# Layer norm to projection: tokens turned as fp32, the fp16 split taken from PSUM, replication by DMA, and new program orders

## The chip, the cores and the metric

One core of a Trainium2 chip runs the whole kernel in one launch. The metric is device time in microseconds (us), as the median of several executions. The engines are TensorE (PE, with its weight loads as PEld), VectorE (DVE), ScalarE (ACT), GpSimd (POOL) and SyncE (SP), which here issues every DMA.

## The reference

The input is 32 images of 56x56 pixels with 32 channels. Each passes three residual stages:

```
x = x + conv3x3(sign(batchnorm(groupnorm(x))), sign(W) * mean|W|)
t = tokens of x                                  # 3136 tokens of 32 channels
n = layernorm(t)
q, k = elu(n Wq + bq) + 1, elu(n Wk + bk) + 1;  v = n Wv + bv      # 16 heads of 32
t = t + dense( linear attention of q, k, v, with cos/sin position weights )
n = layernorm(t)
p = softmax(n Wr + br); the two largest, renormalised
t = t + sum over those two experts of p_e * (n W_e + b_e)          # 8 experts
```

The statistics of group norm and batch norm run over all images first. After that the images are independent.

## The kernel before

A prologue (about 100 us) loads constants and reads all images once for the statistics. Then a software pipeline runs over the images. An image is cut into 7 tiles of 4 groups of 112 tokens ("slots", 28 of them). The work on an image is cut into steps with short names. Each step has a part on one or several engines, tied by semaphores: the instruction that produces increments one, the engine that consumes waits on it. Each engine executes its own list strictly in order, so an engine that waits at one step delays everything behind it.

The steps that matter here, with the image they handle left out:

- XT, CV: turn the input, binarise it (VectorE, `nat`), shift it by DMA (`shifted`), convolve.
- XC, SM1, PN1: center, sum the squares (VectorE), and on GpSimd the power -0.5 and the product `xn`, the normalised tokens of layer norm 1. SM2, PN2 are the same for layer norm 2.
- XH1, PL1, ZT (layer norm 1) and XH2, PL2, ZU (layer norm 2): the way from `xn` to `z1` and `z2`, the stationary or moving operand of the projections. The operand has 128 rows: 32 channels as fp16 high part, 32 as fp16 low part, and both again. XH (L700, ScalarE) rounds `xn` to fp16 into `parts`, PL (L799, GpSimd) subtracts to get the low part, ZT/ZU (L564, TensorE) turns `parts` by 60 fp16 transposes per layer norm (in two halves) into PSUM, and ScalarE (L707) copies each half to `z1` or `z2`.
- K (L572, L712, L987), KX (L581), Q (L597, L717, L993): projections on TensorE, exponential on ScalarE into `ebuf`, the elu on VectorE.
- DN, SU, RC, RL, R, RP, NM, T2: the denominator, its reciprocal, the product with q, the numerator and the residual. R multiplies on VectorE, RP on GpSimd (L811).
- LG, RT, GT: router logits from `z2`, top two on VectorE in seven small steps, gates on GpSimd. F: expert outputs on TensorE, weighting on VectorE (L1077), sums on GpSimd. OUT: residual and store.

PSUM has three two-bank slots for the large steps (the ring) and one bank for the others. TensorE's order gives out the slots; a slot is given on when the step that read it has incremented the semaphore that the table `READ` names.

The order on each engine comes from one table of times, `schedule()`, in units of a fourteenth of the distance between two images, plus a shift per engine and kind of step (`SHIFTS`). `iteration` sorts the steps of all images in flight by these times; the loop body holds two images. The times only set orders; nothing in them is waited for.

SP's list has, per image, 8 loads of `xt` (XT), 4 shifts (CV) and 8 stores (OUT).

Of the kernel before, what the change touches and what calls it, by code (L numbers as in the profile page):

```python
# [114 lines left out]
def schedule():  # L137

    s = []

    def add(kind, times):
        s.extend((t, kind, n) for n, t in enumerate(times))

    add("XT", [-24.14, -23.34])
    add("PN1", [-17.31])
    add("CS", [-14.79, -11.79])
    add("CV", [-14.45, -13.54])
    add("SM1", [-11.44])
    add("XC", [-10.93])
    add("XH1", [-8.16])  # L150
    add("PL1", [-7.75])
# [1 line left out]
    add("K", [-4.38, -3.66, -2.55, -1.21, 0.54, 0.91, 1.06, 1.88, 2.79, 3.86, 3.98, 4.74, 5.56, 5.92])
    add("KX", [-3.23, -1.67, -0.88, 0.05, 0.97, 2.10, 2.91, 3.87, 4.15, 4.57, 4.89, 6.46, 6.67, 7.34])
    add("Q", [2.98, 3.91, 4.65, 4.95, 5.62, 6.62, 7.16, 8.31, 9.88, 10.38, 10.52, 12.26, 13.90, 14.65])
    add("KT", [6.21])
    add("G", [8.50, 8.82])
    add("RC", [9.77, 15.03])
    add("DN", [10.15, 10.35, 10.44, 10.49, 14.98, 15.34, 15.49, 15.52])
    add("SU", [11.02, 16.18])  # L160
    add("RL", [12.26, 17.24])
    add("RP", [13.08, 14.28, 14.98, 16.29, 17.59, 20.72, 21.54])
    add("R", [13.68, 14.39, 14.83, 15.67, 18.34, 19.18, 23.61])
    add("TB", [13.86])
    add("NM", [14.84, 17.25, 19.11, 19.90, 22.22, 22.79, 26.05])
    add("T2", [20.74, 23.54, 23.69, 26.93])
    add("PL2", [24.89])
    add("S2", [24.98, 25.01, 26.93, 29.27])
    add("PN2", [26.23])
    add("SM2", [28.77])  # L170
    add("XH2", [30.71])
    add("ZU", [32.28, 32.83])
    add("LG", [33.34])
    add("RT", [33.55, 33.84, 34.99, 35.32, 36.13, 36.23, 36.52])
    add("F", [36.72, 37.24, 37.85, 38.49, 39.59, 41.30, 43.82])
    add("GT", [38.21])
    add("OUT", [48.76])
    return sorted(s)
# [19 lines left out]
def iteration(engine, i):  # L198

    shift = SHIFTS[engine]  # L200
    steps = sorted((t + shift.get(kind, 0), t, kind, n) for t, kind, n in SCHEDULE)
    out = []
    for t, t0, kind, n in steps:
        d = int(t // PERIOD)
        out.append((t - PERIOD * d, t0, kind, i - d, n))
    return [(kind, m, n) for _, _, kind, m, n in sorted(out) if 0 <= m < B]
# [53 lines left out]
def build(nc, x, gamma, beta, conv_taps, conv_rows, wq, wk, wv, wd, wd_b, we, eyec, eyem, mean4, pair, dsum, sel,  # L260
          p2c, tabdc, tabnc, tabkc, firstc, validc, out):
    ctx = ExitStack()
    with ctx:
# [232 lines left out]
        def _(pe):  # L496
# [31 lines left out]
            def step(kind, m, n, rd):  # L528
# [27 lines left out]
                elif kind in ("ZT", "ZU"):  # L556
                    ln = kind == "ZU"
                    pe.wait_ge(parts_made[ln], m.at(1, 1))
                    pe.wait_ge(eye16_made, 1)
                    of = o.bitcast(F16)  # L560
# [571 lines left out]
```

## Time and profile before

| | |
|---|---|
| median of 3 executions | 2692.53 us (2686.22 to 2696.71) |
| the profiled execution, span from first to last instruction | 2691.5 us |
| TensorE busy in it | 2363.6 us (88%) |
| VectorE busy | 2278.2 us (85%) |
| ScalarE busy | 1743.1 us (65%) |
| GpSimd busy | 1865.1 us (69%) |

The profiled span and the median differ by 1.0 us, so sums made against the one hold for the other. The page cuts the span into 40 slices; TensorE and VectorE are 90% busy or a little more from the sixth slice to the third from last. Before that lies the prologue and the filling of the pipeline, behind it the draining. A view by source line gives the durations of one instruction, a view by time the neighbours of one instruction and what it waited for.

### The profile page before, as it was taken

How to read it: one execution, taken by the hardware profiler on the slowest of the kernel's cores; microseconds unless marked ns; L12 is line 12 of the kernel's file. 1: busy time of each engine (PE TensorE's matmuls, PEld its weight loads, DVE VectorE, ACT ScalarE, POOL GpSimd, SP SyncE). 2: the span in 40 equal slices, each digit the busy share in tenths (PEclk: the TensorE clock that was granted, in tenths of full speed). 3: DMA queues.
4: the chain of work that ended last, by engine and by line, in shares of the span. 5: the costliest groups of instructions: out<-in, count | busy, mean ns of one | idle time of the engine just before them, and what ended most of it. 6: DMA issues, size and time to landing. Idle time of an engine off the chain costs nothing.

```text
span 2691.5 us, 57490 instructions
## 1 busy us (share of the span) xinstructions
PE 2363.6 (88%) x19300; PEld 1162.4 (43%) x19300; DVE 2278.2 (85%) x2849; ACT 1743.1 (65%) x2821; POOL 1865.1 (69%) x1479
## 2 busy tenths in 40 slices
PE   3479999999999999998999999899898999999972
PEld 3324444444444444444444444444444444444442
DVE  4457999898998989898898989999898989999973
ACT  0167777676776767666776767777676767777630
POOL 0124777777777777776777777777777777777677
PEclk7589999999999999999999999999999999999995
DMA  9200000000000000000000000000000000000000
GB/s 261 34 13 10 11 16 17 10 8 17 17 17 17 17 17 5 14 17 17 17 16 17 6 12 17 17 17 16 18 12 7 16 17 17 17 11 7 7 7 12
DMA packets 235817, 55.16 MB, mean 20 GB/s; under 512 B 229648, under 2 KB 230528, under 8 KB 235360
## 3 DMA queue, kind: packets, MB, share of 16 engines
q1 hardware_dynamic: 235488, 50.96, 9.4%
q8 instruction: 184, 3.01, 0.5%
q14 instruction: 145, 1.19, 0.2%
HBM read 31.19 MB, written 12.85 MB: 16 GB/s over the span
## 4 chain that ended last, share of the span: by engine, by line
PE 41%; DVE 32%; issue 17%; ACT 5%; POOL 2%; DMA 1%; DVEq 1%; SPq 1%; ACTq 0%; POOLq 0%
PE ps L606 7%; DVE kbuf L987 7%; PE ps L581 6%; DVE qbuf L993 5%; PE ps L572 4%; PE ps L623 4%; PE ps L597 3%; PE ps L564 3%; DVE route L1052 3%; PE ps L657 3%; PE ps L632 3%; DVE prod L1077 2%; DVE rs L1010 2%; ACT ebuf L717 2%; PE ps L645 2%
## 5 line engine op out<-in xcount | busy, mean ns | idle before, releaser
L712 ACT ACTIVATE ebuf<-ps,small 112x1024 f32<-112x1024 f32 x448 | 498.5, 1113 | 279.0 <-PE ps L572 242.0
L987 DVE SCALAR_TENSOR_TENSOR kbuf<-ps,ebuf 112x1024 f32<-112x1024 f32 x448 | 542.7, 1211 | 113.1 <-ACT ebuf L712 110.1
L811 POOL TENSOR_TENSOR qbuf<-spread_r,qbuf 128x896 f32<-128x896 f32 x224 | 473.9, 2116 | 179.4 <-ACT spread_r L747 179.3
L993 DVE SCALAR_TENSOR_TENSOR qbuf<-ps,ebuf 128x896 f32<-128x896 f32 x448 | 485.8, 1084 | 84.5 <-ACT ebuf L717 62.6
L717 ACT ACTIVATE ebuf<-ps,small 128x896 f32<-128x896 f32 x448 | 451.4, 1008 | 122.8 <-PE ps L597 71.1
L581 PE MATMUL ps<-kbuf,xcs 112*64 112x512 f32 x1792 | 488.8, 624 | 39.1 <-issue 32.7
L789 POOL TENSOR_TENSOR rstd<-varr,power 112x28 f32<-112x28 f32 x64 | 307.2, 4800 | 183.1 <-DVE varr L977 179.5
L632 PE MATMUL ps<-qbuf,gmat 128*64 128x224 f32 x3584 | 387.5, 358 | 39.4 <-DVE pbuf L1021 35.9
L840 POOL TENSOR_TENSOR prod<-prod 112x512 f32<-112x512 f32 x224 | 285.7, 1276 | 103.0 <-DVE prod L1077 103.0
L747 ACT ACTIVATE spread_r<-ps 128x896 f32<-128x896 f32 x224 | 205.5, 917 | 171.1 <-PE ps L623 162.0
L632 PEld LDWEIGHTS ps<-qbuf,gmat 128*64 128x64 f32 x3584 | 237.0, 137 | 157.0 <-DVE pbuf L1021 44.0
L1077 DVE TENSOR_TENSOR prod<-ps,gate 112x1024 f32<-112x1024 f32 x224 | 269.6, 1215 | 32.8 <-POOL gate L830 17.7
L572 PE MATMUL ps<-wk,z 128*112 128x512 f16 x896 | 281.7, 397 | 10.0 <-DVE qbuf L993 3.4
L623 PE MATMUL ps<-rs,sel 128*128 128x448 f16 x896 | 249.0, 367 | 44.1 <-issue 36.5
L1015 DVE TENSOR_TENSOR qbuf<-ps,qbuf 128x896 f32<-128x896 f32 x224 | 242.1, 1081 | 24.4 <-PE ps L623 24.4
L597 PE MATMUL ps<-z,wq 128*128 128x448 f16 x896 | 248.3, 359 | 14.8 <-DVE kbuf L987 7.5
L606 PE MATMUL ps<-qbuf,dmat 128*32 128x448 f32 x1792 | 226.4, 550 | 1.9 <-DVE pbuf L1021 1.7
L799 POOL TENSOR_TENSOR parts<-xn,parts 112x896 f16<-112x896 f32 x64 | 121.1, 1892 | 117.5 <-ACT parts L700 117.5
L707 ACT ACTIVATE z<-ps 128x1568 f16<-128x1568 f16 x128 | 188.9, 1476 | 9.9 <-PE ps L564 9.8
L843 POOL TENSOR_TENSOR prod<-prod 112x256 f32<-112x256 f32 x224 | 164.6, 735 | 17.6
L581 PEld LDWEIGHTS ps<-kbuf,xcs 112*64 112x64 f32 x1792 | 89.4, 136 | 199.9 <-issue 187.5
L623 PEld LDWEIGHTS ps<-rs,sel 128*128 128x128 f16 x896 | 59.7, 99 | 240.0 <-issue 212.4
(133 smaller groups left out, 3530.2 us busy)
## 6 DMA issues: line engine op xcount, KB each, us to landing
qbuf<-in_x SPq DMA_DIRECT2D x8, 1568.0 KB, 11.6
xt<-in_x SPq DMA_DIRECT2D x256, 49.0 KB
out<-ffn SPq DMA_DIRECT2D x256, 49.0 KB
shifted<-nat SPq DMA_DIRECT2D x128, 52.6 KB, 5.0
qbuf<-in_sel SPq DMA_DIRECT2D x1, 1024.0 KB, 11.8
tabn<-in_tabnc SPq DMA_DIRECT2D x1, 784.0 KB, 13.5
p<-in_p2c SPq DMA_DIRECT2D x1, 528.0 KB, 10.4
tabd<-in_tabdc SPq DMA_DIRECT2D x1, 448.0 KB, 11.0
```

The source lines that it names most:

```text
L572: mm = pe.matmul(o[0:PT, k, :], z1[:, m.par, PT * s:PT * s + PT], wk16[:, :], start=True, stop=True)
L581: mm = pe.matmul(kt_bank[64 * k:64 * k + 64, :], xcs[:, 2 * n + k, :, :].rearrange("p a c -> p (a c)"), kbuf[:, n % 2, DH * k:DH * k + DH] ...
L597: mm = pe.matmul(o[:, k, 0:G * PT], wq16[:, 128 * (k0 + k):128 * (k0 + k) + 128], z1[:, m.par, G * PT * j:G * PT * (j + 1)], start=True, s ...
L606: mm = pe.matmul(o[32 * j:32 * j + 32, 0:HW4], dmat[:, m.par, c, :, :].rearrange("p a h -> p (a h)"), qbuf[:, c, 4 * h + j, :], start=(c = ...
L623: mm = pe.matmul(o[:, k, 0:HW4], sel16[:, 128 * a:128 * a + 128], rs[:, j // 4, :], start=True, stop=True)
L632: mm = pe.matmul(o[64 * v:64 * v + 64, 0:2 * PT].rearrange("p (a t) -> p a t", a=2), gmat[:, m.par, c, :, :].rearrange("p a o -> p (a o)") ...
L712: act.activation(ebuf[0:PT, 0, :].rearrange("p (a b) -> p a b", a=2), o[0:PT, :, :], ACT.Exp, bias=minus_one[0:PT, :]).then_inc(kexp_made, 1)
L717: act.activation(ebuf[:, 1, 0:2 * G * PT].rearrange("p (a b) -> p a b", a=2), o[:, :, 0:G * PT], ACT.Exp, bias=minus_one).then_inc(qexp_ma ...
L811: nc.gpsimd.tensor_tensor(qbuf[:, 2:4, n, :], spread_r[:, :, :], qbuf[:, 2:4, n, :], ALU.mult)\
L987: v.scalar_tensor_tensor(kbuf[:, n % 2, :].rearrange("p (a b) -> p a b", a=2), o[0:PT, :, :], 1.0, ebuf[0:PT, 0, :].rearrange("p (a b) -> ...
L993: v.scalar_tensor_tensor(qbuf[:, k0:k0 + 2, j, :], o[:, :, 0:G * PT], 1.0, ebuf[:, 1, 0:2 * G * PT].rearrange("p (a b) -> p a b", a=2), AL ...
L1077: v.tensor_tensor(prod[:, n % 2, :, :].rearrange("p s (e c) -> p (s e) c", c=C), o[0:PT, :, :].rearrange("p k (s c) -> p (k s) c", c=C), g ...
```

## The change

The way from `xn` to `z` is rebuilt, and the orders of all engines are new.

1. XH and PL are gone, with `parts`. ZT/ZU on TensorE now turns `xn` itself, as fp32: per layer norm 7 transposes (4 in the first half, 3 in the second), each of a whole tile of 4 slots, 128 rows in PSUM.
2. ScalarE rounds each half from PSUM to the fp16 high part `zhl[:, 0]`; VectorE subtracts it from PSUM into the fp16 low part `zhl[:, 1]` and then frees the slot.
3. SP waits for both halves and issues 16 DMAs of 32 partitions x 784 elements (49 KB) per layer norm: four groups, four copies. They write `z1` or `z2`, which are now laid out by group, tile, token.
4. K's first step and LG wait on TensorE for all 16 DMAs of their layer norm.
5. `schedule()` and `SHIFTS` give way to `ORDER`, a table of its own for each engine.

```diff
-    add("ZT", [-6.30, -2.45])
...
-SCHEDULE = schedule()
-SHIFTS = {
...
+ORDER = {
+    "tensor": {
...
+        "ZU": [29.53, 30.25],
...
 def iteration(engine, i):
-    shift = SHIFTS[engine]
-    steps = sorted((t + shift.get(kind, 0), t, kind, n) for t, kind, n in SCHEDULE)
+    for kind, times in ORDER[engine].items():
+        for n, t in enumerate(times):
...
@@ sync, step @@
+                if kind in ("ZT", "ZU") and n == 0:
+                    ln = kind == "ZU"
+                    sp.wait_ge(zlow_made[ln], m.at(2, 2))
+                    for r in range(4):
+                        for g in range(G):
+                            dst = z2[32 * r:32 * r + 32, g] if ln else z1[32 * r:32 * r + 32, m.par, g]
+                            sp.dma_start(dst.rearrange("p j t -> p (j t)"),
+                                         zhl[ln][32 * g:32 * g + 32, r % 2, :]).then_inc(z_in[ln], 16)
@@ tensor, ZT and ZU @@
-                    pe.wait_ge(parts_made[ln], m.at(1, 1))
-                    for k in range(14):
-                        for q, w in (((0, 32), (32, 32), (64, 32), (96, 32)) if k == 0 else ((0, 64), (64, 64))):
-                            mm = pe.matmul(of[q:q + w, ...], parts[ln][:, 14 * n + k, ...], eye16, is_transpose=True, ...)
+                    pe.wait_ge(xn_made[ln], m.at(1, 1))
+                    for j in range(4 * n, 4 * n + HALF[n]):
+                        mm = pe.transpose(o[:, 0, PT * (j % 4):PT * (j % 4) + PT], xn[ln][:, 4 * j:4 * j + 4, :], eye)
@@ tensor, K (LG the same with z_in[1]) @@
-                    pe.wait_ge(z_made[0], m.at(2, n // 7 + 1))
+                    pe.wait_ge(z_in[0], m.at(256, 256))
@@ scalar @@
-                elif kind in ("XH1", "XH2"):
-                    act.activation(parts[ln][:, :, 0:C], xn[ln][:, :, :], ACT.Copy).then_inc(high_made[ln], 1)
@@ scalar, ZT and ZU @@
-                    act.activation(dst.rearrange(...), o.bitcast(F16)[:, :, 0:7 * PT], ACT.Copy).then_inc(z_made[ln], 1)
+                    act.activation(zhl[ln][:, 0, a:b], o[:, 0, 0:b - a], ACT.Copy).then_inc(high_made[ln], 1)
@@ gpsimd @@
-                elif kind in ("PL1", "PL2"):
-                    nc.gpsimd.tensor_tensor(parts[ln][:, :, C:2 * C], xn, parts[ln][:, :, 0:C], ALU.subtract)
@@ vector, ZT and ZU @@
+                    v.tensor_tensor(zhl[ln][:, 1, a:b], o[:, 0, 0:b - a], zhl[ln][:, 0, a:b], ALU.subtract)
```

Three places of the orders follow, all from the loop body. SP's list, from one image's shifts to the next image's loads; `out_0<-ffn` are the stores of OUT, and the row repeats eight times. Before:

```order
L483 DMA shifted<-nat 32x29x29 x4
L485 REGISTER_ALU
L489 ISA
L489 DMA out_0<-ffn 28x7x64
...
L470 ISA
L470 DMA xt<-in_x 28x7x64
```

And after the change, where `z2<-zhl2` is ZU of the image before, and `z1<-zhl1` is ZT of an image three further on:

```order
L482 DMA z2<-zhl2 32x784 x16
L485 REGISTER_ALU
L489 ISA
L489 DMA out_0<-ffn 28x7x64
...
L482 DMA z1<-zhl1 32x784 x16
L470 REGISTER_ALU
L475 DMA shifted<-nat 32x29x29 x4
```

The 16 DMAs of ZT stand behind the stores, and the shifts, which stood ahead of the stores, stand behind both.

VectorE's list from K5 to DN; `kbuf` is K, `qbuf<-ps,qbuf` is R, `prod` is F, `dcs` is DN. Before:

```order
L987 SCALAR_TENSOR_TENSOR kbuf<-ps,ebuf 112x1024
L985 REGISTER_ALU
L987 SCALAR_TENSOR_TENSOR kbuf<-ps,ebuf 112x1024
L998 REGISTER_ALU
L422 REGISTER_ALU
L1002 TENSOR_TENSOR dcs<-ps,tabd 96x448
```

After:

```order
L975 SCALAR_TENSOR_TENSOR kbuf<-ps,ebuf 112x1024
L1002 ISA
L1003 TENSOR_TENSOR qbuf<-ps,qbuf 128x2x448
L973 REGISTER_ALU
L975 SCALAR_TENSOR_TENSOR kbuf<-ps,ebuf 112x1024
L1060 REGISTER_ALU
L414 ISA
L1065 TENSOR_TENSOR prod<-ps,gate 112x1024
L986 REGISTER_ALU
L414 ISA
L990 TENSOR_TENSOR dcs<-ps,tabd 96x448
```

K5 and K6 followed each other directly; now an R stands between them, and an F ahead of DN. No two K are neighbours in the new list.

TensorE's list where ZU stands; `wk16` is K, `kbuf,xcs` is KX, `sel16` is R or RP, `dcs` is SU. Before:

```order
L572 MATMUL ps<-wk16,z1 112x512 x2
L581 MATMUL ps<-kbuf,xcs 64x512 x2
L534 REGISTER_ALU
L558 REGISTER_ALU
L564 MATMUL ps<-eye16,parts2 32x112 x4
L564 MATMUL ps<-eye16,parts2 64x112 x26
L534 REGISTER_ALU
L623 MATMUL ps<-rs,sel16 128x448 x2
```

After:

```order
L567 MATMUL ps<-wk16,z1 112x512 x2
L576 MATMUL ps<-kbuf,xcs 64x512 x2
L534 REGISTER_ALU
L558 ISA
L560 MATMUL ps<-eye_center,xn2 128x112 x4
L534 REGISTER_ALU
L609 MATMUL ps<-dcs,dsum_sb 64x224 x2
L534 REGISTER_ALU
L618 MATMUL ps<-rs,sel16 128x448 x2
```

ZU has moved forward in the image's distance: it stood behind K10 and KX8 of a later image, and stands now behind that image's K7 and KX5, ahead of SU.

## Rows read from the trace of the kernel before

**Rows 1.** The page's first part: span, busy time of each engine.
```profile
span 2691.5 us, 57490 instructions
PE 2363.6 (88%) x19300; PEld 1162.4 (43%) x19300; DVE 2278.2 (85%) x2849; ACT 1743.1 (65%) x2821; POOL 1865.1 (69%) x1479
```
**Rows 2.** Line L974, once per image: durations ns, first and last start.
```profile
L974 DVE TENSOR_REDUCE ssum<-sq x32: 1073/1076/1086, 125.4 to 2458.8; 112x28 f32<-112x896 f32 x32
```
**Rows 3.** One stretch: length, busy PE, PEld, DVE, ACT, POOL, clock, DMA share, GB/s.
```profile
400.00:2300.00 1900.00, 1757.04 (x14492) 847.10 (x14494) 1699.50 (x2051) 1325.42 (x2141) 1422.91 (x1130) 0.99 0.08 15
```
**Rows 4.** VectorE's waits in that stretch: us in total, times, longest.
```profile
DVE kbuf L987 <- ACT ebuf L712: 63.6, 81, 1.8
DVE qbuf L993 <- ACT ebuf L717: 41.6, 60, 1.5
DVE nat L958 <- PE ps L539: 24.1, 24, 1.0
```
**Rows 5.** Order of time, one image, ScalarE and VectorE: start, duration, idle before.
```profile
1310.07 1.49 ACT L707 ACTIVATE z<-ps 128x1568 f16<-128x1568 f16 x1
...
1312.48 1.09 DVE L993 SCALAR_TENSOR_TENSOR qbuf<-ps,ebuf 128x896 f32<-128x896 f32 x1 [1.47 <-ACT ebuf L717]
...
1365.19 1.23 DVE L987 SCALAR_TENSOR_TENSOR kbuf<-ps,ebuf 112x1024 f32<-112x1024 f32 x1 [1.72 <-ACT ebuf L712]
```
**Rows 6.** Order of time, TensorE: two groups of transposes, each with its successor.
```profile
1300.28 0.60 PE L539 MATMUL ps<-eye_center,xt 112*128 112x112 f32 x4 [0.91 <-DVE pbuf L1021]
1300.71 0.60 PE L572 MATMUL ps<-wk,z 128*112 128x512 f16 x2
...
1308.28 0.99 PE L564 MATMUL ps<-eye,parts 112*32 112x112 f16 x30
1309.11 1.03 PE L581 MATMUL ps<-kbuf,xcs 112*64 112x512 f32 x4
```
**Rows 7.** Groups by line and shape: count, busy us, mean ns, idle before.
```profile
L707 ACT ACTIVATE z<-ps 128x1568 f16<-128x1568 f16 x128 | 188.9, 1476 | 9.9 <-PE ps L564 9.8
...
L799 POOL TENSOR_TENSOR parts<-xn,parts 112x896 f16<-112x896 f32 x64 | 121.1, 1892 | 117.5 <-ACT parts L700 117.5
...
L700 ACT ACTIVATE parts<-xn 112x896 f16<-112x896 f32 x64 | 60.7, 949 | 27.9 <-POOL xn L793 27.9
...
L686 ACT ACTIVATE xres<-ps,small 128x448 f32<-128x448 f32 x32 | 20.1, 628 | 8.3 <-DVE nat L958 8.3
```
**Rows 8.** Two lines of VectorE's two-input operations: ns minimum, median, maximum.
```profile
L1002 DVE TENSOR_TENSOR dcs<-ps,tabd x64: 607/613/621, 195.9 to 2591.6; 128x448 f32<-128x448 f32 x32, 96x448 f32<-96x448 f32 x32
...
L1010 DVE TENSOR_TENSOR rs<-den,r_high x128: 384/829/2797, 200.8 to 2599.1; 64x224 f16<-64x224 f32 x128
```
**Rows 9.** Order of time on SP: first start, duration of the group, DMAs in it.
```profile
2.63 0.43 SPq L438 DMA_DIRECT2D small<-in_beta  x1
...
1308.61 3.43 SPq L483 DMA_DIRECT2D shifted<-nat  x4
1314.16 3.88 SPq L489 DMA_DIRECT2D out<-ffn  x8
```
**Rows 10.** DMA issues: count, KB each, median us from issue to landing.
```profile
shifted<-nat SPq DMA_DIRECT2D x128, 52.6 KB, 5.0
...
small<-in_gamma SPq DMA_DIRECT2D x1, 0.5 KB, 2.0
```
**Rows 11.** Groups by line and shape, as rows 7: steps between producer and user.
```profile
L987 DVE SCALAR_TENSOR_TENSOR kbuf<-ps,ebuf 112x1024 f32<-112x1024 f32 x448 | 542.7, 1211 | 113.1 <-ACT ebuf L712 110.1
...
L789 POOL TENSOR_TENSOR rstd<-varr,power 112x28 f32<-112x28 f32 x64 | 307.2, 4800 | 183.1 <-DVE varr L977 179.5
...
L806 POOL TENSOR_TENSOR xcs<-xn,tabk 112x448 f32<-112x448 f32 x128 | 117.8, 943 | 0.0
...
L793 POOL TENSOR_TENSOR xn<-xc,rstd 112x868 f32<-112x868 f32 x64 | 105.7, 1651 | 7.1 <-POOL rstd L789 4.1
...
L834 POOL TENSOR_TENSOR ffn<-ffn,t 112x896 f32<-112x896 f32 x32 | 66.6, 2082 | 0.2
```

More of the change, by code:

```diff
@@ L134 @@
 MISC = ("XT", "CV", "DN", "SU", "NM", "T2")
[L137 to L151, printed above, removed]
-    add("ZT", [-6.30, -2.45])
[L153 to L178, printed above, removed]
-SCHEDULE = schedule()
-SHIFTS = {
-    "tensor": {},
[8 rows of a table removed]
+ORDER = {
+    "tensor": {
[17 rows of a table added]
+    },
+    "vector": {
[17 rows of a table added]
+    },
+    "scalar": {
[15 rows of a table added]
+    },
+    "gpsimd": {
+        "F": [36.50, 36.53, 37.45, 39.74, 39.75, 42.92, 43.62],
+        "PN2": [29.03],
+        "RP": [12.84, 15.28, 15.78, 16.42, 17.76, 18.46, 21.18],
+        "PN1": [-11.38],
+        "CS": [-11.36, -3.38],
+        "OUT": [45.32],
+        "T2": [18.02, 21.36, 22.75, 26.09],
+        "GT": [32.56],
+    },
+    "sync": {
+        "XT": [-41.70],
+        "ZU": [20.02],
+        "OUT": [34.22],
+        "ZT": [-19.50],
+        "CV": [-28.62],
+    },
 }
@@ L198, in iteration @@
 def iteration(engine, i):
-    shift = SHIFTS[engine]
-    steps = sorted((t + shift.get(kind, 0), t, kind, n) for t, kind, n in SCHEDULE)
     out = []
[L203 to L206, printed above, removed]
+    for kind, times in ORDER[engine].items():
+        for n, t in enumerate(times):
+            d = int(t // PERIOD)
+            out.append((t - PERIOD * d, kind, i - d, n))
+    return [(kind, m, n) for _, kind, m, n in sorted(out) if 0 <= m < B]
 ITERATIONS = range(-3, B + 3)
@@ L305, in build @@
         xn = [sb(f"xn{k}", [PT, SLOTS, C]) for k in (1, 2)]
-        parts = [sb(f"parts{k}", [PT, SLOTS, 2 * C], F16) for k in (1, 2)]
+        zhl = [sb(f"zhl{k}", [128, 2, PATCHES], F16) for k in (1, 2)]
         ssum = [sb(f"ssum{k}", [PT, SLOTS]) for k in (1, 2)]
@@ L367, in build @@
         pe_pre = sem("pe_pre")
-        eye16_made = sem("eye16_made")
         dve_pre = sem("dve_pre")
@@ L388, in build @@
         high_made = [sem(f"high_made{k}") for k in (1, 2)]
-        parts_made = [sem(f"parts_made{k}") for k in (1, 2)]
-        z_made = [sem(f"z_made{k}") for k in (1, 2)]
+        zlow_made = [sem(f"zlow_made{k}") for k in (1, 2)]
+        z_in = [sem(f"z_in{k}") for k in (1, 2)]
         xcs_made = sem("xcs_made")
@@ L557, in step @@
                     ln = kind == "ZU"
[L558 to L566 removed]
+                    pe.wait_ge(xn_made[ln], m.at(1, 1))
+                    for j in range(4 * n, 4 * n + HALF[n]):
+                        mm = pe.transpose(o[:, 0, PT * (j % 4):PT * (j % 4) + PT],
+                                          xn[ln][:, 4 * j:4 * j + 4, :].rearrange("p s c -> p (s c)"), eye[0:PT, 0:PT])
                     mm.then_inc(ring_full, 1)
                 elif kind == "K":
[L569 removed]
+                    pe.wait_ge(z_in[0], m.at(256, 256))
                     for k in range(2):
                         s = 2 * n + k
[L572 removed]
+                        mm = pe.matmul(o[0:PT, k, :], z1[:, m.par, s % G, s // G, :], wk16[:, :], start=True, stop=True)
                     mm.then_inc(ring_full, 1)
@@ L596, in step @@
                     for k in range(2):
-                        mm = pe.matmul(o[:, k, 0:G * PT], wq16[:, 128 * (k0 + k):128 * (k0 + k) + 128],
-                                       z1[:, m.par, G * PT * j:G * PT * (j + 1)], start=True, stop=True)
+                        mm = pe.matmul(o[:, k, 0:G * PT].rearrange("p (g t) -> p g t", g=G), wq16[:, 128 * (k0 + k):128 * (k0 + k) + 128],
+                                       z1[:, m.par, :, j, :], start=True, stop=True)
                     mm.then_inc(ring_full, 1)
@@ L703, in step @@
                     act.wait_ge(ring_full, no + 1)
-                    if ln and n == 0:
-                        wait(act, prod_made, m.at(7))
-                    dst = (z2 if ln else z1[:, m.par, :])[:, 14 * PT * n:14 * PT * (n + 1)]
-                    act.activation(dst.rearrange("p (a b) -> p a b", a=2), o.bitcast(F16)[:, :, 0:7 * PT], ACT.Copy)\
-                        .then_inc(z_made[ln], 1)
+                    wait(act, z_in[ln], m.at(256))
+                    a, b = COL[n]
+                    act.activation(zhl[ln][:, 0, a:b], o[:, 0, 0:b - a], ACT.Copy).then_inc(high_made[ln], 1)
                 elif kind == "K":
@@ L791, in step @@
                     pool.wait_ge(rstd_made[ln], m.at(1, 1))
-                    wait(pool, high_made[ln], m.at(1))
+                    wait(pool, high_made[ln], m.at(2))
                     nc.gpsimd.tensor_tensor(xn[ln][:, :, 0:C - 1], xc[ln][:, :, 0:C - 1],
```

29 lines of the change are left out of this document (11 added, 18 removed), and 56 rows, old and new, of tables (ORDER, SHIFTS).

## The prediction

> **What bounds the kernel now.** I read the first part of the page [rows 1]: TensorE 88% and VectorE 85% of the span, the others below 70%. Neither is full, so the question is what the steady distance between two images is made of. The line of the row sum of layer norm 1 runs once per image [rows 2]; from its first to its last start 2458.8 - 125.4 = 2333.4 us pass for 31 distances, 75.27 us each. The rest of the span, 125.4 ahead and 2691.5 - 2458.8 = 232.7 behind, is prologue, filling and draining: 358.1 us. So the span is 358.1 + 31 p, with p = 75.27.
>
> Next a stretch wholly inside the steady part [rows 3]: 1900 us are 25.24 distances, so per image TensorE is busy 69.6 us, VectorE 67.3, ScalarE 52.5 and GpSimd 56.4. The granted clock there is 0.99 of the higher level, 2.4 GHz, so the clock is not the matter. VectorE is idle 75.27 - 67.3 = 8.0 us per image, TensorE 5.7. What ends VectorE's waits there [rows 4]: the exponentials of K and Q on ScalarE, 63.6 + 41.6 = 105.2 us or 4.2 per image, and TensorE's input transposes, 24.1 or 1.0 per image. ScalarE is the latecomer although it is only 70% busy, because it is late at certain places. Two of them in one image [rows 5]: at 1312.48 VectorE has waited 1.47 for an exponential of Q that stood behind the 1.49 us copy to `z` begun at 1310.07; at 1365.19 VectorE waits 1.72 for the second of two K in a row, whose exponential cannot begin before the first K has let `ebuf` go. The reader should see two nearly full engines in step with each other and small waits, not one wall.
>
> **The change part by part.** Per image, two layer norms.
>
> TensorE: a half of the old transposes holds the engine from 1308.28 to 1309.11 [rows 6], 0.83 us; four halves, 3.3 us. The new ones have the shape of the input transposes: four take 1300.71 - 1300.28 = 0.43 us, three by proportion 0.32, and twice that is 1.5. TensorE falls by 1.8 to 67.8.
>
> ScalarE [rows 7]: four copies of 1.476 and two roundings of 0.949 go, 7.8 us. Two roundings of 128x448 come, at 0.628 (same shape, from PSUM), and two of three quarters, 0.47: 2.2. ScalarE falls by 5.6 to 46.9.
>
> GpSimd [rows 7]: two low parts of 1.892 go, 3.8 us, to 52.6.
>
> VectorE gains four subtractions. No such one is in the trace; two rows bound it [rows 8]. One reads PSUM and SBUF at the same size: 0.613 us, between 0.607 and 0.621 in all 64. The other does the same arithmetic (fp32 less its fp16 high part) on half the elements with both operands in SBUF, and takes 0.384 alone, 0.829 in the median and 2.797 at most. The new one has its operands as the first. I take 0.61 and, for three quarters, 0.46, less some 0.1 each that neighbours overlap: 1.9 us per image, with 1.5 and, if all four met what the second row's median meets (0.45 each), 3.7 as ends. VectorE: 69.2.
>
> The Trainium skill (SBUF — State Buffer, "Who interferes with whom") says that a VectorE instruction with two SBUF inputs is blocked by a GpSimd instruction that reads SBUF, and one with a single SBUF input is not. The two rows look like this, steady against 384 to 2797 ns; by the rule the four cost 1.9 us, and without it up to 3.7, or 56 us over 31 images.
>
> The second row also shows a stall that the change can shorten: (0.829 - 0.384) x 4 per image is 1.8 us for this line alone. The low parts that go are 121.1 of GpSimd's 1865.1 busy us, 6.5%, so I count 0.4 us per image with the routing lines, which have the same operands; nothing to 1.8 are the ends.
>
> Waits: of the 4.2 us behind ScalarE the two places above make 3.2. The copy of 1.49 becomes 0.63 or less, and no two K follow each other in the new list. I take 2.6 of the 4.2 as gone, since a new list also brings places of its own. TensorE's 1.8 us are worth 0.6 of what VectorE waits for it. Ends: nothing, and all 5.2. So p = 67.3 + 1.9 - 0.4 + 8.0 - 2.6 - 0.6 = 73.6.
>
> DMA: 32 more per image. In SP's list ZU, the stores, ZT and the shifts now follow each other, and each waits for its producer. Behind ZU's wait stand the stores, whose sum GpSimd makes later than ZU's low part, and ZT, made later still, so nothing that is ready stands behind a wait except the shifts. The price of one issue is bounded [rows 9] by a small constant load, 0.43, and by the shifts (29 short runs per partition), 3.43 / 4 = 0.86; the stores, of the same size as the new ones, are 3.88 / 8 = 0.49. I take 0.49, since one run of 1568 bytes per partition is a simpler pattern than either; 16 take 7.8 us. Landing [rows 10]: 2.0 for a small load, 5.0 for the shifts; I take 2.0. So z is there 9.8 us after its low part, at worst 13.8 + 5.0 = 18.8.
>
> The cover [rows 11]: from ZU's second low part to LG VectorE has four K at 1.21, five Q or R at 1.09 [rows 5], RL (two of 0.83) and the row sum, 1.08: 13.0 us; the short steps between them make up for overlaps. Margin 3 us. For ZT the stores come first: from the row sum GpSimd needs 4.80 + 1.65 + 2 x 0.94 + 2.08 = 10.4 us to the sum to be stored, SP 3.9 for the stores and then 9.8: 24.1. VectorE's list from the row sum to K0 has five K, eight Q, three R and three F of about K's length, 21.6 us, and some thirty short ones that make it 27 to 28; TensorE must be 2 us earlier, 25 to 26. Margin 1 to 2 us, growing by every wait in between. The shifts come behind ZT, so they land 24.1 + 3.4 + 5.0 - 2.0 = 30.5 us after the row sum; CV stands a whole stretch behind K0 in TensorE's list, behind K3, so they stay covered. So I count the DMAs at nothing in the steady part. While the pipeline fills and drains there is less to hide them: the old way from `xn` to z was 0.95 + 1.89 + 0.83 + two copies of 1.48, 6.6 us; the new one is a transpose group, a rounding and two subtractions, 0.43 + 0.63 + 0.61 + 0.46, and 9.8, together 11.9. That is 5 us at each end, 10 in all (ends 0 and 25).
>
> Sum: 358.1 + 31 x 73.6 + 10 = 2650 us, against a span of 2691.5 that is 1.0 below the median of 2692.53.
>
> **The rivals.**
>
> A: the load only changes sides. TensorE and VectorE together are 136.9 us before and 137.0 after; if the engines stay coupled as they are and the new lists bring as many waits as the old, p stays at 75.2 to 75.6 and the time is 358 + 31 x 75.4 + 10 = 2705. For it: the waits are spread over many lines [rows 4], the longest no more than 2 us. Against it: VectorE's largest waits name an engine that loses 5.6 us.
>
> B: z comes late. The place is TensorE's wait at LG (and at K0 behind the stores); it decides from 16 issues at 0.69 us with a landing of 2.0, where the 13 us of cover end. At the upper ends, 18.8, LG is 5.8 us late and, as TensorE stands still in order, so is all behind it: p = 79.4, 358 + 31 x 79.4 + 10 = 2829. At 0.75 us it is one us late, 2680. For it: the shifts, which are the only SBUF to SBUF copies in the trace, cost 0.86 and 5.0 [rows 9, 10]. Against it: the new ones have one run per partition instead of 29, and the stores of equal size are at 0.49.
>
> The Trainium skill (DMA: Bandwidth & Descriptors, "Rules for kernel authors" and the anatomy of one DMA) speaks against the change here: transfers under 64 KB are mostly overhead and should be merged, with about 2.0 us fixed for each. Paid one after another that would be 32 us for 16, 19 more than the cover. An estimate by that page is then p = 92.6 and 3239 us. The trace disagrees so far: the four shifts are issued within 3.43 us and each lands 5.0 after its own issue, so their fixed parts overlap. I give this form 0.02 of B's chance.
>
> C: the new lists do more than I count: all 5.2 us of waits go and the stall of two-SBUF operations falls by its 1.8. p = 67.3 + 1.9 - 1.8 + 2.8 = 70.2 is below what TensorE with 67.8 and its own gaps would follow; I take 71: 2569. For it: every engine has a list of its own now. Against it: TensorE's slack is then 3.2 us, little more than half of 5.7.
>
> **How the numbers follow.** My forecast has 0.50, with p from 72.7 to 74.7 and 2620 to 2685 as its own range; A 0.20, B 0.14, C 0.16. What a measurement of this kernel can tell from no change is about 0.5%, 13.5 us: 2679 to 2706. Faster: nearly all of the forecast, C, and a little of A and B, 0.64. Within: the forecast's upper edge and half of A, 0.14. Slower: the rest of A and most of B, 0.22. The range for 8 in 10 goes from 2560 (C) to 2760 (the milder half of B).
>
> **What would show it.** Right: the distance of row sums near 73.6; VectorE's waits for `ebuf` at about 1.6 us per image instead of 4.2; subtractions steady at 0.61 and 0.46; TensorE never waiting for the `z` DMAs; issues of about 0.49. Wrong: LG's or K's first matmul ended by a DMA (B); VectorE's idle time back at 8 us under other names, above all its own low part behind GpSimd's 4.80 + 1.65 us for layer norm 2, which now ends only some 2 us ahead of it (A); subtractions with a spread.

## The result and the profile after

The changed kernel takes 2605.85 us (median; 2601.92 to 2612.77) against 2691.34 for the kernel before: a ratio of 0.969, 95% interval [0.967, 0.972], 85.5 us less. The profiled execution has a span of 2606.6. The first lines of its page answer to [rows 1]:

```profile
span 2606.6 us, 51821 instructions
PE 2302.2 (88%) x15908; PEld 1110.7 (43%) x15908; DVE 2190.3 (84%) x2976; ACT 1559.9 (60%) x2757; POOL 1733.6 (67%) x1415
...
PE 57%; DVE 21%; issue 11%; POOL 3%; ACT 3%; DMA 2%; SPq 2%; DVEq 0%; ACTq 0%; POOLq 0%
```

The last row is the chain of work that ended last, by engine. In the page of before it reads TensorE 41%, VectorE 32%. The line of the row sum answers to [rows 2], and the same stretch to [rows 3]:

```profile
L957 DVE TENSOR_REDUCE ssum<-sq x32: 1076/1086/1089, 127.0 to 2373.5; 112x28 f32<-112x896 f32 x32
```
```profile
400.00:2300.00 1900.00, 1794.47 (x12541) 848.22 (x12539) 1705.31 (x2251) 1244.97 (x2213) 1385.91 (x1135) 0.99 0.20 37
```

So p = (2373.5 - 127.0) / 31 = 72.47 where it was 75.27, and the rest of the span is 360.1 where it was 358.1. The 2.80 us less per image are the whole gain. The stretch holds 26.22 images: per image TensorE is busy 68.4 us, VectorE 65.0, ScalarE 47.5, GpSimd 52.9.

VectorE has 72 us of new subtractions and yet 88 us less of busy time. The groups by line (count, busy us, mean ns) show where that comes from. These are the operations that stood long behind GpSimd, first after, then before:

```profile
L998 DVE TENSOR_TENSOR rs<-den,r_high 64x224 f16<-64x224 f32 x128 | 56.2, 439 | 3.1 <-ACT r_high L728 0.2
...
L1040 DVE TENSOR_TENSOR route<-route,first 112x224 f32<-112x224 f32 x64 | 25.3, 396 | 0.1
L1036 DVE TENSOR_TENSOR route<-route,rmax 112x224 f32<-112x224 f32 x64 | 25.1, 392 | 2.2
```
```profile
L1010 DVE TENSOR_TENSOR rs<-den,r_high 64x224 f16<-64x224 f32 x128 | 124.9, 976 | 3.4 <-ACT r_high L739 0.5
L1052 DVE TENSOR_TENSOR route<-route,first 112x224 f32<-112x224 f32 x64 | 76.3, 1192 | 1.2
L1048 DVE TENSOR_TENSOR route<-route,rmax 112x224 f32<-112x224 f32 x64 | 61.7, 964 | 2.2
```

RL (the low part of the reciprocal, the first row of each) and the two routing lines fall from 262.9 to 106.6 us, though nothing in them was changed. The reader should compare the means with the shortest times, 384 for RL [rows 8] and 391 for the routing lines. Here is the slower of the two before with its minimum, median and maximum (ns), and one operation in order of time (start, duration) with the GpSimd product that runs at the same time:

```profile
L1052 DVE TENSOR_TENSOR route<-route,first x64: 391/394/2199, 304.6 to 2660.5; 112x224 f32<-112x224 f32 x64
...
1011.44 2.19 DVE L1052 TENSOR_TENSOR route<-route,first 112x224 f32<-112x224 f32 x1
...
1011.30 2.08 POOL L811 TENSOR_TENSOR qbuf<-spread_r,qbuf 128x896 f32<-128x896 f32 x1 [0.31 <-ACT spread_r L747]
```

Before, more than half of RL's operations are stalled (median 829). Of the routing lines, in the images read in order of time, the first of an image's two operations takes 0.39 us and the second is long, so their medians (394 and 393) show nothing; the long one here ends 0.25 us behind the GpSimd product that was running when it began. After, hardly any of these operations is stalled.

What such a stall did is seen in the order of time of the kernel before, on VectorE, GpSimd and TensorE (start, duration, idle before):

```profile
1058.93 1.92 DVE L1010 TENSOR_TENSOR rs<-den,r_high 64x224 f16<-64x224 f32 x2
1060.88 1.09 DVE L993 SCALAR_TENSOR_TENSOR qbuf<-ps,ebuf 128x896 f32<-128x896 f32 x1
1061.89 0.38 DVE L1021 TENSOR_TENSOR pbuf<-ps,tabn 128x224 f32<-128x224 f32 x1
...
1058.48 1.28 POOL L840 TENSOR_TENSOR prod<-prod 112x512 f32<-112x512 f32 x1
1059.85 0.76 POOL L843 TENSOR_TENSOR prod<-prod 112x256 f32<-112x256 f32 x1
...
1060.95 0.54 PE L623 MATMUL ps<-rs,sel 128*128 128x448 f16 x2 [0.34 <-issue]
1062.40 0.60 PE L539 MATMUL ps<-eye_center,xt 112*128 112x112 f32 x4 [0.91 <-DVE pbuf L1021]
```

The pair of RL takes 1.92 us beside GpSimd's products. TensorE's R matmul, which needs its result, starts 0.1 us after its end; and the product `pbuf` behind it on VectorE is late, for which TensorE's input transposes wait 0.91 us. After, the pair that stands clear of GpSimd takes 0.79:

```profile
1336.31 0.79 DVE L998 TENSOR_TENSOR rs<-den,r_high 64x224 f16<-64x224 f32 x2
...
1337.22 2.09 POOL L795 TENSOR_TENSOR qbuf<-spread_r,qbuf 128x896 f32<-128x896 f32 x1 [4.16 <-ACT spread_r L736]
```

TensorE's waits in the stretch (us in total, times, longest), before and after:

```profile
PE ps L581 <- issue: 32.7, 12, 3.2
PE ps L623 <- issue: 30.3, 49, 0.9
PE ps L632 <- DVE pbuf L1021: 27.1, 24, 1.2
PE ps L539 <- DVE pbuf L1021: 21.9, 24, 0.9
```
```profile
PE ps L618 <- issue: 36.1, 12, 3.2
PE ps L567 <- DVE qbuf L981: 24.6, 25, 1.0
PE ps L618 <- DVE kbuf L975: 12.7, 26, 0.5
```

The waits for `pbuf` (1.9 us per image) and at R (1.2) are gone; those for `qbuf` and `kbuf` rise from 1.0 to 1.7. The 12 stops of some 3 us "for nothing that the profile shows" are in both; e10 shows what they go with. VectorE's side, answering to [rows 4]:

```profile
DVE kbuf L975 <- ACT ebuf L701: 63.7, 89, 1.8
DVE qbuf L1003 <- PE ps L618: 29.2, 12, 2.8
...
DVE qbuf L981 <- ACT ebuf L706: 5.0, 26, 0.2
```

It waits 2.6 us per image for exponentials where it was 4.2. The whole gain is Q's, from 1.6 to 0.2; K's wait is 2.4 where it was 2.5. For TensorE's matmuls at R it waits 1.1 where it was 0.7, and its idle time is 7.4 where it was 7.9. The transfers: 16 issues take 10.59 to 11.03 us, 0.66 to 0.69 each, and land in 1.9.

```profile
1335.12 10.59 SPq L482 DMA_DIRECT2D z<-zhl  x16
1354.22 11.03 SPq L482 DMA_DIRECT2D z<-zhl  x16
```

The second group is layer norm 1's: its last transfer lands at 1354.22 + 11.03 + 1.9 = 1367.2, and TensorE comes to K0 without a wait 1.6 us later. The first group is layer norm 2's and lands at 1335.12 + 10.59 + 1.9 = 1347.6; LG begins 0.9 us later (start, duration):

```profile
1348.52 1.56 PE L646 MATMUL ps<-we,z 128*112 128x8 f16 x28
...
1368.76 0.59 PE L567 MATMUL ps<-wk,z 128*112 128x512 f16 x2
```

### The profile page after: what moved, and what is told of

Same layout as the page of the kernel before. It is cut to its first block, busy times and chain, and to the rows that moved or that the text cites. A ratio compares the mean times of both kernels' runs of the same rounds, so it can differ in the third digit from the quotient of the medians.

```text
span 2606.6 us, 51821 instructions
## 1 busy us (share of the span) xinstructions
PE 2302.2 (88%) x15908; PEld 1110.7 (43%) x15908; DVE 2190.3 (84%) x2976; ACT 1559.9 (60%) x2757; POOL 1733.6 (67%) x1415
## 4 chain that ended last, share of the span: by engine, by line
PE 57%; DVE 21%; issue 11%; POOL 3%; ACT 3%; DMA 2%; SPq 2%; DVEq 0%; ACTq 0%; POOLq 0%
PE ps L576 11%; PE ps L627 9%; PE ps L567 6%; PE ps L601 6%; DVE qbuf L981 6%; PE ps L618 5%; PE ps L592 4%; DVE kbuf L975 4%; PE ps L652 3%; DVE rs L998 2%; PE ps L553 2%; PE ps L646 2%; PE ps L560 2%; PE ps L640 2%; DMA qbuf<-in_x 2%
## 5 line engine op out<-in xcount | busy, mean ns | idle before, releaser
L795 POOL TENSOR_TENSOR qbuf<-spread_r,qbuf 128x896 f32<-128x896 f32 x224 | 468.6, 2092 | 354.5 <-ACT spread_r L736 354.5
L975 DVE SCALAR_TENSOR_TENSOR kbuf<-ps,ebuf 112x1024 f32<-112x1024 f32 x448 | 544.3, 1215 | 106.6 <-ACT ebuf L701 103.0
L576 PE MATMUL ps<-kbuf,xcs 112*64 112x512 f32 x1792 | 482.9, 617 | 6.8 <-DVE kbuf L975 6.2
L567 PE MATMUL ps<-wk,z 128*112 128x512 f16 x896 | 287.7, 404 | 61.0 <-DVE qbuf L981 33.6
L1065 DVE TENSOR_TENSOR prod<-ps,gate 112x1024 f32<-112x1024 f32 x224 | 272.8, 1220 | 34.8 <-PE ps L652 19.2
L601 PE MATMUL ps<-qbuf,dmat 128*32 128x448 f32 x1792 | 237.1, 569 | 1.1 <-DVE pbuf L1009 1.1
L567 PEld LDWEIGHTS ps<-wk,z 128*112 128x112 f16 x896 | 90.3, 131 | 267.4 <-issue 99.7
L652 PE MATMUL ps<-we,z 128*112 128x256 f16 x896 | 148.0, 291 | 22.3 <-DVE prod L1065 10.2
L576 PEld LDWEIGHTS ps<-kbuf,xcs 112*64 112x64 f32 x1792 | 96.3, 136 | 148.9 <-issue 96.2
```

The costliest lines, as they stand in the source:

```text
L567: mm = pe.matmul(o[0:PT, k, :], z1[:, m.par, s % G, s // G, :], wk16[:, :], start=True, stop=True)
L576: mm = pe.matmul(kt_bank[64 * k:64 * k + 64, :], xcs[:, 2 * n + k, :, :].rearrange("p a c -> p (a c)"), kbuf[:, n % 2, DH * k:DH * k + DH] ...
L601: mm = pe.matmul(o[32 * j:32 * j + 32, 0:HW4], dmat[:, m.par, c, :, :].rearrange("p a h -> p (a h)"), qbuf[:, c, 4 * h + j, :], start=(c = ...
L795: nc.gpsimd.tensor_tensor(qbuf[:, 2:4, n, :], spread_r[:, :, :], qbuf[:, 2:4, n, :], ALU.mult)\
L975: v.scalar_tensor_tensor(kbuf[:, n % 2, :].rearrange("p (a b) -> p a b", a=2), o[0:PT, :, :], 1.0, ebuf[0:PT, 0, :].rearrange("p (a b) -> ...
```

## The experiments

The ratio given is to the kernel before, with its interval; "to the changed kernel" is by medians. The changed kernel's four executions lie between 2601.92 and 2612.77, so differences to it of less than some 10 us are hardly told from nothing; the kernel before, taken again beside each group of experiments, had medians of 2692.5, 2691.9 and 2689.2. TensorE's account per image, worked out for every run from its row sum and its stretch, is what the verdicts rest on in the end:

```
                          time    p      TensorE busy + idle
before                    2691.3  75.27  69.6 + 5.7
after                     2605.9  72.47  68.4 + 4.0
e1  new path, old lists   2848.5  79.61  70.2 + 9.4
e2  old path, new lists   2808.2  79.29  71.4 + 7.9
e3  fillers at routing    2684.2  74.76  68.5 + 6.2
e4  fillers elsewhere     2715.2  75.63  69.5 + 6.1
e6  DMAs doubled          3258.9  91.62  72.7 + 19.0
e7  transposes doubled    2677.2  74.66  69.5 + 5.2
e8  variance on ScalarE   2607.5  72.42  68.6 + 3.8
e9  subtractions cut      2597.6  72.19  68.0 + 4.2
e10 loop of four          2573.6  71.43  68.2 + 3.2
e11 before, transposes+   2699.3  75.38  70.6 + 4.8
e12 before without RL     2614.6  72.85  69.2 + 3.7
e13 after without RL      2600.5  72.29  68.4 + 3.9
```

**Each half of the change alone (e1, e2).** e1 is the changed kernel with the old lists, the turned tokens at places of their own and SP's list the new one:

```
-ORDER = { ... }
+ORDER = old_order()      # SCHEDULE + SHIFTS of before without XH, PL; ZT at -8.31, -8.04, ZU at 29.53, 30.25
```

> The new path from the normalised tokens to z, under the old orders; only ZT and ZU (with no old place that fits) and SyncE's list stand where the new table has them. Theory O (the new orders make the gain): the distance between images stays at 74.5 to 76 us, ratio to the kernel before 0.99 to 1.01, and VectorE's two-SBUF-operand lines (routing L1036, L1040, and RL L998 by the changed kernel's numbers) still stall by 4 us or more per image. Theory P (the path makes it: TensorE 1.2 to 1.8 us shorter, ScalarE 5.6): 72.5 to 73.5 us, ratio 0.970 to 0.980, whatever these lines do.

Measured 2848.53, ratio 1.059 [1.057, 1.061]. e2 is the kernel before with the new lists; the roundings, low parts and old transposes got places that I chose (PL2 right behind PN2):

```
+        "XH2": [28.69], "XH1": [-9.50],       # scalar; ZU 30.015, 30.055, ZT -7.57, -7.40
+        "PL2": [29.30], "PL1": [-10.65],      # gpsimd
```

> The old path (rounding and low part on ScalarE and GpSimd, 60 fp16 transposes, two copies, no z DMAs) under the new orders; XH, PL, ZT and ZU are put where their producers allow it. Theory O: 72.5 to 74 us between images, ratio 0.97 to 0.98, the stalls of the routing lines mostly gone as in the changed kernel. Theory P: 75 to 76.5 us, ratio 0.995 to 1.015, since TensorE has its 1.2 to 1.8 us back and ScalarE its copies.

Measured 2808.21, ratio 1.043 [1.041, 1.045]. Both mixtures are slower than both kernels, which neither theory had. As measures of path and lists they fail, since in each the odd steps stand at places found by hand. The stalls still say something, RL in e1 and then in e2:

```profile
L1001 DVE TENSOR_TENSOR rs<-den,r_high 64x224 f16<-64x224 f32 x128 | 115.5, 903 | 14.6 <-ACT r_high L731 12.7
```
```profile
L1068 DVE TENSOR_TENSOR route<-route,first 112x224 f32<-112x224 f32 x64 | 82.6, 1291 | 1.1
L1026 DVE TENSOR_TENSOR rs<-den,r_high 64x224 f16<-64x224 f32 x128 | 52.8, 413 | 3.0 <-ACT r_high L755 0.2
```

RL is stalled with the old lists and free with the new ones, whatever the path. The routing lines are stalled in both: in e1, whose rows are not shown here, they have means of 535 and 1067 ns. What the path and the lists are worth apart is therefore not shown.

**Stalls put back (e3, e4).** Four GpSimd products of 112x448 more per image, in e3 two behind T2 0 and two behind RP 5, beside the routing; in e4 all four behind RP 2:

```
+                    wait(pool, fill_sem, m.at(4, base + k))
+                    nc.gpsimd.tensor_tensor(fillbuf[:, :], tabn[0:PT, 0:2, :]..., tabd[0:PT, 0, 0:448], ALU.mult)
```

> The changed kernel with four more GpSimd products per image (112x448, both operands in SBUF, about 0.94 us each, result unused): two behind the first T2, two behind the sixth RP, in GpSimd's idle time, while VectorE does its routing steps. If the stall of VectorE's two-SBUF-operand operations by GpSimd is real and no longer present in the changed kernel: the routing lines go from 0.39 to well over 0.6 us in the mean, 1 to 3 us per image. Theory V (VectorE's stall was what the orders won): the distance between images grows by most of that, 1 to 2 us, ratio to the changed kernel 1.01 to 1.03. Theory T (TensorE is the wall now, 68.4 of 72.5 us busy, and VectorE has 7 us of slack): below 0.7 us, under 1%.

e3: 2684.16, ratio 0.997 [0.996, 0.998], 78 us over the changed kernel: V, with 2.3 us per image a little more than it had. The routing operations stall again, 77 us more over all five of their lines, of which the first two are shown, and TensorE's wait for `pbuf` is back at 1.3 us per image:

```profile
L1048 DVE TENSOR_TENSOR route<-route,rmax 112x224 f32<-112x224 f32 x64 | 64.0, 1000 | 2.2
L1052 DVE TENSOR_TENSOR route<-route,first 112x224 f32<-112x224 f32 x64 | 50.6, 790 | 0.1
```
```profile
PE ps L629 <- DVE pbuf L1021: 32.9, 24, 1.4
```

> The control to the filler at routing: the same four GpSimd products per image, all behind the third RP, where GpSimd idles 4 us and VectorE has only operations with one SBUF operand. All theories: the routing lines stay at 0.39 us; the distance moves by less than 0.4 us (0.5%), unless the next RP or layer norm's power on GpSimd is late.

e4: 2715.22, ratio 1.009 [1.007, 1.011], 109 us over the changed kernel. As a control it failed: the routing lines stayed at 392 and 399 ns, but the fillers met RL.

```profile
L1008 DVE TENSOR_TENSOR rs<-den,r_high 64x224 f16<-64x224 f32 x128 | 147.4, 1152 | 3.0 <-ACT r_high L730 0.2
```
```profile
PE ps L569 <- DVE qbuf L991: 75.7, 24, 3.2
```

The second row is TensorE's largest wait in e4, 3.0 us per image where it was 0.9. The order of time shows how it hangs on RL:

```profile
1306.98 4.80 POOL L779 TENSOR_TENSOR fillbuf<-tabn,tabd 112x448 f32<-112x448 f32 x4
...
1310.26 3.82 DVE L1008 TENSOR_TENSOR rs<-den,r_high 64x224 f16<-64x224 f32 x2
1315.43 1.09 DVE L991 SCALAR_TENSOR_TENSOR qbuf<-ps,ebuf 128x896 f32<-128x896 f32 x1
...
1316.58 0.64 PE L569 MATMUL ps<-wk,z 128*112 128x512 f16 x2 [3.22 <-DVE qbuf L991]
```

The pair of RL takes 3.82 us in place of 0.8, the row sum and a Q stand behind it in VectorE's list, and TensorE waits 3.22 us for that Q. So a stall put into RL does pass into TensorE's time in the changed kernel. Of e4's 3.2 us more per image, 1.0 is TensorE's busy time, at a granted clock of 0.97 of 2.4 GHz where it was 0.99.

Both runs also load GpSimd by itself. In e3 VectorE's F waits 0.5 us per image for the gates and ScalarE 0.6 for a centering, waits that reach 4 us in the stretch nowhere in the changed kernel; in e4 no other engine's wait for GpSimd reaches 4 us in the stretch. What these waits cost was not measured.

**What is the limit now (e7, e8, e9)?** After e3 my theory was that all of VectorE's time counts. Three runs against it:

```
-                    for j in range(4 * n, 4 * n + HALF[n]):          # e7
+                    for j in 2 * list(range(4 * n, 4 * n + HALF[n])):
+                    act.activation(varr[ln][:, :], ssum[ln][:, :], ACT.Identity, bias=ln_eps[0:PT, :], scale=1.0 / C)   # e8, off VectorE
-v.tensor_tensor(zhl[ln][:, 1, a:b], o[:, 0, 0:b - a], zhl[ln][:, 0, a:b], ALU.subtract)                # e9
+v.tensor_tensor(zhl[ln][:, 1, a:a + 56], o[:, 0, 0:56], zhl[ln][:, 0, a:a + 56], ALU.subtract)
```

> The changed kernel with the fp32 transposes of both layer norms done twice into the same PSUM: 14 more TensorE instructions an image, 1.5 us by their distance (four in 0.43 us), 3.8 us by their summed durations. Theory V (VectorE, with its stalls, sets the distance; TensorE has 4.0 us idle in an image): most of it goes into TensorE's idle time, 2605 to 2625 us. Rival P (TensorE is the wall now: busy 68.4 of 72.5 us, 57% of the chain of waits): the whole of it comes on top, 1.5 to 3.8 us an image, 2652 to 2724 us.

> The changed kernel with the two small variance operations of an image (112x28, sum times 1/32 plus epsilon) on ScalarE in place of VectorE, where the profile after shows them at 598 ns mean against a minimum of 168. Theory V (a stall of VectorE behind GpSimd passes into the time as it is): 38 us of VectorE go, the time becomes 2565 to 2575 us. Rival P (TensorE is the wall now): no more than 10 us go, 2595 to 2605 us. A second rival, that ScalarE does them later and the reciprocal roots on GpSimd come late: 2610 to 2640 us.

> The changed kernel with the four subtractions of an image that make the low parts done on 56 of their 448 or 336 columns; the other low parts stay zero, so that part of the computation is left out. The profile after has 619 and 503 ns for them, 71.8 us in the run; about 0.15 us each are left, 52 us go. Theory V (VectorE's busy time passes into the time as it is): 2550 to 2560 us. Rival P (TensorE is the wall now): 2590 to 2606 us.

e7: 2677.16, ratio 0.995 [0.992, 0.997], plus 71 us. e8: 2607.45, ratio 0.969 [0.967, 0.971], plus 2, with a new wait of TensorE at LG for the transfers, 0.2 us per image, that may hide a small gain. e9: 2597.56, ratio 0.965 [0.963, 0.967], minus 8, though VectorE has 40 us less to do. None of the three has the time that the theory asked for. So it falls: in the changed kernel the distance follows TensorE, its work and its stops, and VectorE's time counts only where TensorE waits for it. Of e7's 2.2 us per image, TensorE's busy time is 1.1; the rest is its stops, two in a turn of the loop where there was one:

```profile
PE ps L618 <- issue: 64.2, 24, 3.3
```

**The transfers (e6).** Each cut into two of 16 partitions:

```
+                            for p in range(2):
+                                sp.dma_start(dst...[16 * p:16 * p + 16, :], zhl[ln][32 * g + 16 * p:32 * g + 16 * p + 16, r % 2, :])
```

> The changed kernel with each of the 32 transfers of an image cut into two of half the partitions: the same bytes, 32 issues per layer norm in place of 16. In the profile after, SyncE issues them 0.66 us apart, the last one lands about 1.5 us before the K and router matmuls come to it. Theory M (the transfers are free only because the new lists keep them 1.5 us ahead of the matmuls): 16 more issues are 10.6 us more, 9 us past the margin at each of two places in an image; TensorE waits at K and at LG, and the time becomes 2605.9 + 31 x (9 to 18) = 2885 to 3165 us. Rival N (the transfers have slack that the profile does not show, or half-sized ones are issued in half the time): 2600 to 2620 us.

Measured 3258.92, ratio 1.211 [1.208, 1.214]. SyncE's issues and TensorE's largest waits:

```profile
1301.95 20.91 SPq L483 DMA_DIRECT2D z<-zhl  x32
```
```profile
PE ps L647 <- DMA z<-zhl: 173.7, 20, 9.2
PE ps L568 <- DMA z<-zhl: 131.9, 20, 7.3
```

Half-sized transfers cost the same 0.65 us to issue, and the lateness comes out near the 9 us worked out: 8.7 at LG, 6.6 at K. Theory M holds, and the time is above its end. Of the 19.2 us more per image the two waits are 14.7, within M's 9 to 18. TensorE's busy time rises by 4.2, in a stretch in which it stops and starts and whose granted clock is 0.89 of 2.4 GHz where it was 0.99. The rest of the span grows by 53 us.

**The loop's turn (e10).** Four images in a turn in place of two:

```
-LOOP_FIRST, LOOP_LAST = 3, B - 4
+LOOP_FIRST, LOOP_LAST, TURN = 3, B - 6, 4
```

> The changed kernel with its loop turning over four images in place of two (24 images in 6 turns, two more written out), the same lists and the same work. In the profile after, TensorE stands once per turn for 3.0 us with no releaser (36.1 us in 12 turns of the steady stretch), and the one with doubled transposes stood 5.4 us per turn. Theory L (this stop belongs to the loop's turn): half the stops go, about 18 to 20 us of 2605.9: 2583 to 2590 us, with TensorE's waits without a releaser at about 18 us in the stretch. Rival F (it belongs to so many instructions or images fetched, not to the turn): 2600 to 2612 us.

Measured 2573.6, ratio 0.956 [0.954, 0.958]: 32 us better than the changed kernel, below L's 2583 to 2590, and the fastest version here.

```profile
PE ps L618 <- issue: 15.2, 5, 3.3
```

The stop belongs to the turn, as L has it: 13 turns have 12 returns to the start of the loop and showed 12 stops, 6 turns have 5 returns and show 5. Why TensorE stands there, the profile does not tell. Seven turns fewer give 32.3 us, 4.6 each, more than the 3.0 that TensorE stands; VectorE's wait for R behind it falls as well (29.2 to 13.5 us), but what makes up the difference was not taken apart.

**RL and TensorE in the kernel before (e11, e12, e13).**

```
-                    for k in range(14):                               # e11, ZT and ZU of before
+                    for k in [*range(14), *range(7, 14)]:
-                        last = v.tensor_tensor(rs[64:128, n, ...], den[q, 0:HALFW], r_high[q, :], ALU.subtract)   # e12, e13
+                    v.tensor_reduce(few[:, 0:2], den[:, 0:8]..., AX_X, ALU.add).then_inc(r_made, 1)
```

> The kernel before with half of its fp16 transposes done twice into the same PSUM: 0.41 us more in each of four groups, 1.65 us an image, about what the change takes from TensorE. Theory P (TensorE's work passes whole into the time in the kernel before, as doubling the transposes did in the changed one): plus 51 us, 2735 to 2750 us. Rival Q (TensorE has slack there, 5.7 us idle in an image, and VectorE's waits are what counts): 2692 to 2712 us.

> The kernel before with the low part of the reciprocal (two subtractions of 64x224 with both operands in SBUF, twice an image, 124.9 us in the run, up to 2.8 us for a pair alone) left out; a 0.1 us sum with one operand stands in its place and the low rows stay zero. Theory S (a stall of this line makes VectorE's next product late, and TensorE waits for it: 0.91 us once an image before its input transposes): TensorE's waits for the product fall from 1.94 to about 1.0 us an image and the time to 2640 to 2665 us. Rival V (all of VectorE's time counts): minus 117 us, 2575 us. Rival 0 (VectorE's work there lies beside TensorE's): 2680 to 2692 us.

> The changed kernel with the same line left out in the same way: 56.2 us of VectorE's time and no stalled pair, since the profile after shows 439 ns for one. Theory P (in the changed kernel TensorE's work and its own stops set the distance): 2595 to 2606 us, as with the subtractions cut. Rival V (VectorE's time counts): 2555 to 2565 us.

e12 and e13 leave the low part of the reciprocal out of the computation, its work together with its stall; the sum in its place takes 0.15 us. e11: 2699.31, ratio 1.003 [1.002, 1.005], plus 10 us: Q. In the kernel before, TensorE had slack: of 1.0 us more busy time per image, 0.1 comes through to the distance. The added work shortens its wait for `pbuf` at L632 from 27.1 to 15.6 us. e12: 2614.62, ratio 0.972 [0.969, 0.974], minus 74.6. e13: 2600.49, ratio 0.966 [0.964, 0.969], minus 5.4 to the changed kernel. e12's waits of TensorE:

```profile
PE ps L633 <- DVE pbuf L1021: 27.9, 25, 1.1
PE ps L582 <- issue: 27.1, 12, 2.6
PE ps L573 <- DVE kbuf L990: 8.9, 24, 0.5
```

Of the four rows of before, those at L539 (0.9 us per image) and at L623 (1.2) are gone (the lines are numbered one higher here). S has the right mechanism and was too small: it priced only the wait for `pbuf`, and not the wait at R, which needs RL's result.

## Why the prediction came out as it did

Faster, and inside the range; but 44 us below the predicted time and 14 below its own range of 2620 to 2685. In the prediction's sum VectorE was to be busy for 67.3 + 1.9 - 0.4 = 68.8 us per image and idle for 4.8; measured are 65.0 and 7.4. The two errors, 3.8 too much and 2.6 too little, partly cancel, so that p came out as near as 73.6 to 72.5 is in part luck. Step by step:

- **Rest of the span.** +10 forecast, +2.0 measured. TensorE waits for `z` only while filling and draining, twice at each place.
- **Stall of two-operand lines.** This is the step that failed, a term of the right kind and far too small: "I count 0.4 us per image with the routing lines ... nothing to 1.8 are the ends". With L1059 and L1062 of the routing and the variance, 327.1 us became 169.8: 4.9 us per image (the variance by itself went up, from 30.3 to 38.2). Three errors: the end of 1.8 was RL alone by its median, 0.829, where its mean is 0.976; the routing lines' own means, 964 and 1192 ns, were not used, though they alone gave 2.75 us per image (138.0 us less 128 x 0.39, over 32); and 0.4 follows from no sum shown, since 6.5% of 1.8 is 0.1. The term was put down to GpSimd's load, but the stall goes by what stands beside what: e1 and e2 show RL stalled or free by the lists, with GpSimd's low parts there (e2) or gone (e1).
- **What the stall was worth.** Left out of the kernel before, RL gives 74.6 us (e12), where the change gave 85.5; left out of the changed kernel, 5.4 (e13). So this gain has been used up. RL's share in the change is not the 74.6, since e12 takes out all of its 124.9 us of work and the change only 68.7, and how the 85.5 us divide between RL, the routing, TensorE's 1.2 us per image and the waits for exponentials is not shown. That the routing's share also counts is made likely by e3, not shown by a removal.
- **Waits behind ScalarE.** Per image, 2.6 of 4.2 forecast as gone, 1.6 measured; 1.6 forecast to stay, 2.6 did. Of the two places named, Q's behind the copy went. K's wait stayed as large as it was, though no two K follow each other in VectorE's list: in one image K6, K7 and K8 wait 0.44, 0.16 and 0.92, and each time ScalarE itself had waited for TensorE's matmul of that K. Here is K8, on ScalarE and VectorE:

```profile
1331.56 1.11 ACT L701 ACTIVATE ebuf<-ps,small 112x1024 f32<-112x1024 f32 x1 [0.66 <-PE ps L567]
...
1332.71 1.23 DVE L975 SCALAR_TENSOR_TENSOR kbuf<-ps,ebuf 112x1024 f32<-112x1024 f32 x1 [0.92 <-ACT ebuf L701]
```

So these waits carry ScalarE's name, and TensorE was the late one. Other waits came, and VectorE's idle time fell by 0.5 in all. The caveat of rival A, idle time back under other names, was partly right.
- **Subtractions.** 1.9 forecast, 71.8 / 32 = 2.2 measured; 619 and 503 ns where 0.61 and 0.46 were named, with a minimum, median and maximum of 496, 561 and 625 over all 128, so no stall, as with the row they were priced by. For these lines the trace agrees with the Trainium skill's rule (SBUF — State Buffer, "Who interferes with whom"): one SBUF input steady, two SBUF inputs (RL) stretched from 384 to 2190 ns even after. But the variance, with one SBUF input, ranges from 168 to 1112 ns after (L960). The Trainium skill's sentence on one input, in the same section, excepts VectorE's two-port modes, which the prediction left out; no run here shows in which mode the variance ran. Cutting the subtractions gives 8 us (e9), at the edge of what can be told.
- **TensorE.** 1.8 less forecast, 1.2 measured. Its worth was read from VectorE's side; e11 shows that such work was nearly free before, and e7 that it is not any more. "Two nearly full engines in step with each other and small waits, not one wall" held for the kernel before and not for the one after.
- **DMA.** An issue takes 0.66 where 0.49 was taken, landing 1.9 where 2.0 was; 12.5 us to `z` in place of 9.8. The cover held, by 1.6 us at K0 where 1 to 2 were forecast, but by only 0.9 at LG where it was 3. B's point of 0.69 us was all but reached, and e6 shows what lies behind it. The Trainium skill (DMA: Bandwidth & Descriptors, "Anatomy of one DMA", for DMAs that GpSimd issues) has about 2.0 us fixed for each DMA, near the 1.9 measured. The prediction's estimate of 32 us for 16, one after another, does not hold: 16 are issued within 11 us, and the median from issue to landing is 1.9.
- **C** named the right term, the stall, with the wrong size and with waits that did not go; its p of 71 was not reached even with seven turns of the loop fewer (71.43, e10).

## What to carry over

Where an operation's mean lies far above its minimum, take mean less minimum times count as a term of its own, and look at what waits behind its end. Do not go by the median: it shows no stall when every second operation is stalled. Here leaving out a subtraction of 0.38 us, stalled to 0.98 on average, was worth 75 us of 2689, because a matmul needed its result and a product stood behind it. An engine that is no limit before a change can be the limit after it, so add or remove a little work on each engine again before the next change. And look for stops that return once per turn of a loop.
